# A gated attention and feed-forward block on one core: lead units regrouped over three bank pairs, first loads split, gate and up of two tiles in thirds

## The chip, the cores and the metric

The kernel runs on one core of one Trainium2 chip. A core has five instruction streams: TensorE (PE; its weight loads are listed as PEld), VectorE (DVE), ScalarE (ACT), GpSimd (POOL) and SyncE (SP). Each works through its own list in order and waits on semaphores that the others raise. The metric is the time of one execution in microseconds (us); lower is better.

## The reference

The inputs are x (4 x 256 x 256), a context of the same shape, two gates, and the weights of a gated feed-forward part with 704 hidden columns. Two residual steps are computed:

```python
x = x + tanh(g_xattn[0]) * attention(layernorm(x), ctx, ctx)
x = x + tanh(g_ffn[0]) * ffn(layernorm(x), w_gate_up, w_down)
```

`attention` is causal, with 16 heads of 16 columns and 256 rows in each of the 4 batches. `ffn` rounds to 127 steps (by the largest magnitude of a row) its input, both weights and `h = silu(gate) * up`, and multiplies the rounded `h` by the rounded `w_down`.

## The kernel before, in words

The 1024 rows of x are eight tiles of 128 rows, two tiles to a batch. Every engine's order of work is written out by hand, and semaphores (`s[...]`) carry each result to its reader. The work falls into three stretches.

**Lead (to 21 us).** SyncE's queue loads x batch by batch and then the weights `wgu`; ScalarE's queue loads the context batch by batch and then `wd`. VectorE takes the mean and variance of x (`stats`), GpSimd the power for `rstd`, and `ln` writes the normalised x into `q_pad`, padded to 32 columns a head. GpSimd copies the context into `k_pad` (`k_copy`), likewise padded. TensorE transposes both with matmuls against `ident` (`turn`, with kinds "k", "q" and, for q with its row maxima, "q2"), ScalarE copies the result from the two PSUM banks `ps_t` to `kT` or `qT` (`take`). A first pass of scores (`mask`, `scores`) gives every row's maximum, which VectorE's `row_max` takes from PSUM and puts beside q. The pass has 24 units; a unit is eight heads of a batch's first tile, or four heads of its second tile against the keys of both. The first seven units (`LEAD`) run over three pairs of PSUM banks (`p1_pair`): units 0 and 1, 2 and 3, 4 and 5, then 6. `TURNS` says which transposes follow which step, and `KEEP` how many matmuls on zeros are put ahead of them.

**Slots (21 to 74 us).** Each of 17 slots does a unit of the first pass and a unit of the second pass (`scores_t`, keys by rows, 24 units in all): ScalarE's `exponential`, GpSimd's causal `select`, TensorE's `values`. Weights are scaled, rounded and transposed in between, and the normalised attention output, the residual and the second layernorm of batches 0 and 1 (`normalise`, `residual_1`, `centre`, `scale_x`) are fitted in on VectorE.

**Tail (from 74 us).** The last second-pass units are done by `fill`, batches 2 and 3 go through the same steps, and the feed-forward part runs tile by tile, n = 0 to 7:

- TensorE `gate_up(n)`: 1408 columns into three banks, in steps of 512, 512 and 384;
- VectorE `scale_gu(n)`: PSUM times the weights' scales into `gu` (line 702);
- ScalarE `silu(n)` (503), GpSimd `times_up(n)` (362; VectorE does tile 7, 750);
- VectorE `max_h(n)` (706), and `scale_h(n)`, three small steps (713 to 717);
- ScalarE `round_h(n)` (509; VectorE does tile 7, 756), TensorE `turn_h(n)` (1024), ScalarE `take_h(n)` (516), TensorE `down(n)` (1033);
- ScalarE `scale_y(n)` (523; VectorE from tile 5 on, 724), GpSimd `scale_out` and `residual` (378, 387; VectorE for the last tile, 766), and the store.

`gu`, `hv`, `hw` and `hr` have two buffers each, so `scale_gu(n)` also waits for `times_up(n - 2)`. `gate_up(0)` follows the last `fill`, and VectorE's `scale_gu(0)` stands behind all steps of batch 2. The sum of a matmul on zeros is never read.

## Time and profile before

| | |
|---|---|
| median of 3 runs | 130.91 us (130.84 to 131.86) |
| profiled execution, time | 130.65 us |
| its span, first to last instruction | 128.8 us |
| mean granted TensorE clock | 0.984 |
| busy, share of span | PE 82%, DVE 74%, ACT 59%, POOL 51% |

The span is what the trace's rows cover; 1.85 us of the profiled execution's time lie around it. A busy share says nothing alone: TensorE is the busiest over the span as a whole, but not in each stretch. In a timeline row the first number is the start, the second the length of the instruction or of several alike; "idle" is the engine's wait just ahead of it, with what ended it. The granted clock is given as a share of 2.4 GHz.

### The profile page before, as it was taken

To read this page: it belongs to the slowest core of one execution; us is meant where nothing else is said; L and a number is where in the kernel's file an instruction comes from. 1 tells how busy PE (TensorE), PEld (TensorE's weight loads), DVE (VectorE), ACT (ScalarE), POOL (GpSimd) and SP (SyncE) were. 2 spreads that over 40 slices of the span, in tenths; PEclk is the share of its full clock that TensorE was granted. 3 is DMA by queue.
4 is the path that set the end of the run, shared out by engine and by line. 5 is a ranking of instruction groups with operands and counts; after the bars stand their busy time and mean duration, and the time that the engine had idled before them with its cause. 6 is when DMAs were issued, how large, how long until landed. Compare 5 with 4: busy or idle time off the path is not lost.

```text
span 128.8 us, 3039 instructions
## 1 busy us (share of the span) xinstructions
PE 105.7 (82%) x1206; PEld 64.2 (50%) x1206; DVE 95.1 (74%) x181; ACT 75.6 (59%) x105; POOL 65.3 (51%) x97
## 2 busy tenths in 40 slices
PE   6869999799899989998998787979857567865570
PEld 2448665456577657765664463543523334433240
DVE  6497973899963559891489750499899999999942
ACT  0543312468556926856946458968705687999610
POOL 6758500178868211433111436237315994599960
PEclk9999999999999999999999999999999999999985
DMA  3999500000000000000000000000000001001132
GB/s 82 370 360 366 145 5 0 0 5 0 3 5 0 5 0 3 0 8 0 5 0 0 5 0 0 5 0 0 0 0 0 5 0 41 0 0 43 55 108 81
DMA packets 5325, 5.49 MB, mean 43 GB/s; under 512 B 576, under 2 KB 5056, under 8 KB 5312
## 3 DMA queue, kind: packets, MB, share of 16 engines
q1 hardware_dynamic: 3952, 3.54, 8.6%
q10 hardware_dynamic: 1360, 1.77, 3.9%
q8 instruction: 9, 0.15, 0.5%
q14 instruction: 4, 0.03, 0.1%
HBM read 4.26 MB, written 1.05 MB: 41 GB/s over the span
## 4 chain that ended last, share of the span: by engine, by line
PE 49%; DVE 25%; POOL 9%; ACT 6%; issue 5%; DMA 3%; DVEq 0%; POOLq 0%; ACTq 0%
PE psum L875 16%; DVE q_pad L611 9%; PE psum L827 5%; DVE qT L702 4%; PE psum L912 4%; POOL kT L362 4%; PE psum L862 3%; DMA ctx_sb<-in_ctx_dram 3%; PE psum L889 3%; DVE hmax L706 3%; PE psum L859 3%; DVE x L632 2%; PE psum L818 2%; PE psum L840 2%; ACT probs L457 2%
## 5 line engine op out<-in xcount | busy, mean ns | idle before, releaser
L611 DVE TENSOR_REDUCE q_pad<-psum 128x4 f32<-128x1024 f32 (+1 forms) x24 | 29.1, 1224 | 17.0 <-PE psum L875 16.8
L318 POOL TENSOR_SCALAR_AFFINE_SELECT probs<-probs 128x512 f32<-128x512 f32 (+1 forms) x24 | 18.9, 789 | 39.7 <-ACT probs L457 39.7
L457 ACT ACTIVATE probs<-psum 128x1024 f32<-128x1024 f32 x24 | 24.2, 1024 | 18.8 <-PE psum L889 11.2
L875 PE MATMUL psum<-kT,qT 17*128 17x128 f32 (+1 forms) x256 | 24.1, 341 | 1.0 <-ACT qT L437 0.8
L875 PEld LDWEIGHTS psum<-kT,qT 17*128 17x128 f32 x256 | 16.8, 185 | 7.1 <-issue 6.4
L362 POOL TENSOR_TENSOR kT<-kT,qT 128x704 f32<-128x704 f32 x7 | 11.8, 1681 | 10.7 <-ACT kT L503 10.6
L889 PE MATMUL psum<-qT,kT 17*128 17x256 f32 x128 | 16.3, 402 | 0.8 <-ACT probs L457 0.8
L437 ACT COPY qT<-psum 128x512 f32<-128x512 f32 x16 | 9.1, 586 | 11.2 <-PE psum L827 10.8
L1010 PE MATMUL psum<-w1T,xqT 128*128 128x512 bf16 (+1 forms) x48 | 10.7, 362 | 5.3 <-DVE qT L702 4.5
L702 DVE TENSOR_TENSOR qT<-psum,sw_row 128x1408 f32<-128x1408 f32 x8 | 12.9, 1614 | 0.0
L827 PE MATMUL psum<-ident,q_pad 128*128 128x128 f32 x64 | 9.6, 280 | 1.6 <-issue 0.8
L889 PEld LDWEIGHTS psum<-qT,kT 17*128 17x128 f32 x128 | 10.2, 184 | 1.3 <-ACT probs L457 1.0
L503 ACT ACTIVATE kT<-qT,sx 128x704 f32<-128x704 f32 x8 | 7.0, 880 | 6.0 <-DVE qT L702 6.0
L912 PE MATMUL psum<-probs,k_pad 128*17 128x256 f32 x128 | 10.0, 385 | 0.0
L827 PEld LDWEIGHTS psum<-ident,q_pad 128*128 128x128 f32 x64 | 7.0, 140 | 5.5 <-issue 2.1
L1010 PEld LDWEIGHTS psum<-w1T,xqT 128*128 128x128 bf16 x48 | 4.3, 98 | 10.5 <-DVE qT L702 5.4
L780 PE MATMUL psum<-zeros 128*128 128x512 bf16 x22 | 7.5, 473 | 1.2 <-DVE zeros L561 1.2
L893 PE MATMUL psum<-qT,kT 17*128 17x128 f32 x128 | 8.1, 283 | 0.0
L1033 PE MATMUL psum<-w2T,kT 128*128 128x256 bf16 x48 | 6.9, 283 | 1.2 <-DVE o_sb L724 0.7
L862 PE MATMUL psum<-causal,ident_b 128*128 128x256 bf16 x32 | 6.0, 275 | 2.3 <-DVE q_pad L611 2.2
L706 DVE TENSOR_REDUCE hmax<-kT 128x1 f32<-128x704 f32 x8 | 7.0, 877 | 0.1
L893 PEld LDWEIGHTS psum<-qT,kT 17*128 17x128 f32 x128 | 6.8, 186 | 0.6 <-issue 0.6
(96 smaller groups left out, 195.7 us busy)
## 6 DMA issues: line engine op xcount, KB each, us to landing
wgu_sb<-in_L_ffn_w_gate_up_dram SPq DMA_DIRECT2D x1, 1408.0 KB, 12.2
ctx_sb<-in_ctx_dram ACTq DMA_DIRECT2D x4, 256.0 KB, 5.4
x_sb<-in_x_dram SPq DMA_DIRECT2D x4, 256.0 KB, 5.0
out_dram<-o_sb SPq DMA_DIRECT2D x8, 128.0 KB, 1.7
...
gates<-in_g_ffn_dram SPq DMA_DIRECT2D x1, 0.5 KB, 7.3
```

The costliest lines, as they stand in the source:

```text
L318: pool.affine_select(out=ap, in_=ap, compare_op=ALU.is_ge, fill=0.0, base=0, pattern=[[0, n_blocks], [1, P]], channel_multiplier=-1).then_ ...
L362: pool.tensor_tensor(hw[:, e, :], hv[:, e, :], gu[:, e, I:2 * I], ALU.mult).then_inc(s["hw_made"], 1)
L457: act.activation(probs[:, j % RING, :], p2_pair(j), ACT.Exp, scale=SCALE).then_inc(s["probs_made"], 1)
L611: dve.tensor_reduce(to, ps, AX.X, ALU.max, negate=True).then_inc(s["p1_free"], 1)
L702: dve.tensor_tensor(gu[:, e, :], ps_gu[e], sw1_row[:, :], ALU.mult).then_inc(s["gu_scaled"], 1)
L706: dve.tensor_reduce(hmax[:, n:n + 1], hw[:, n % 2, :], AX.X, ALU.max, apply_absolute_value=True).then_inc(s["hmax_made"], 1)
L827: last = pe.transpose(to[:, c * P:(c + 1) * P], chunk(q_pad, n, c), ident[:, :])
L875: last = pe.matmul(to, rows(qT, row)[:, n, c, :], keys, start=False, stop=(r == 3), skip_group_check=True)
L889: last = pe.matmul(p2_pair(j)[:, g * BANK + i * S:g * BANK + (i + 1) * S], rows(kT, row)[:, QT * b, c, :], rows(qT, row)[:, QT * b:QT * b ...
L893: last = pe.matmul(p2_pair(j)[:, g * BANK + i * P:g * BANK + (i + 1) * P], rows(kT, row)[:, QT * b + 1, i, :], rows(qT, row)[:, QT * b + 1 ...
L912: last = pe.matmul(ps_o[col:col + KC, at:at + S], k_pad[:, QT * b, h, 0:KC], probs[:, j % RING, g * BANK + i * S:g * BANK + (i + 1) * S], ...
L1010: last = pe.matmul(ps_gu[n % 2][:, at:to], xqT[:, n, c, :], w1T[:, c, at:to], start=(c == 0), stop=(c == DT - 1))
```

## The change

- **Loads.** Tile 0 of x comes over SyncE's queue and tile 1 over ScalarE's. ScalarE then issues the context of batches 0 and 1, waits for batch 0, copies it into `k_pad` itself, and only then issues `wd`. The context of batches 2 and 3 goes over SyncE's queue.
- **Lead.** Units 0 and 1, 2, 3 and 4, 5 and 6, with the transposes dealt anew; `stats(2)` ahead of all row maxima; `ln(1)` on GpSimd; paddings, `rstd` and `ident_h` in another order there; 7 + 2 matmuls on zeros instead of 8 + 12.
- **Behind the slots.** Gate and up of tiles 0 and 1 are computed in thirds of 512, 512 and 384 columns, alternately in banks 0 and 1, among the last second-pass units, and VectorE scales each third (`scale_third`). Tiles 2 to 7 are scaled in two halves (`scale_gate`, `scale_up`), and `gu` has three buffers (one of them in the context's room). `scale_h` is parted into `step_h` and `scale_h`.
- **Moves.** `take_o(2)` from ScalarE to VectorE; batch 3's residual from VectorE to GpSimd (`residual_last`), with the gate put into the reciprocal; `centre_last` from GpSimd to ScalarE (Identity with a bias). The last `hr` is shared by ScalarE and VectorE, and the last y has a bank of its own (`ps_y_last`).
- The orders of all engines behind the slots are laid anew, and the matmuls on zeros with them.

```diff
--- before.py
+++ after.py
 TURNS = {
...
-    ("lead", 0): [("k", 2), ("q", 2)],
-    ("lead", 1): [("q2", 0), ("k", 3)],
-    ("lead", 2): [("q", 3)],
-    ("lead", 3): [("q2", 1)],
+    ("lead", 0): [("k", 2)],
+    ("lead", 1): [("q", 2)],
+    ("lead", 2): [("q2", 0), ("k", 3)],
+    ("lead", 3): [("q", 3), ("q2", 1)],
...
-KEEP = {"start": 8, ("lead", 0): 2, ("lead", 1): 3, ("lead", 2): 4, ("lead", 3): 3, ("slot", 16): 2}
+KEEP = {"start": 7, ("lead", 3): 2, ("slot", 16): 2}
...
+    EARLY = 2
+    THIRDS = [(0, BANK), (BANK, 2 * BANK), (2 * BANK, 2 * I)]
...
-        gu = q_room[:, 0:4 * I].rearrange("p (e n) -> p e n", e=2)
+        gu = [q_room[:, 0:2 * I], q_room[:, 2 * I:4 * I], ctx_sb[:, :, :].rearrange("p t d -> p (t d)")[:, 0:2 * I]]
...
+        ps_y_last = banks(3, 1)[:, 0:D]
+
+        ps_zeros = banks(1, 1)
...
         def _(sp):
-            for b in range(B):
+            sp.dma_start(x_sb[:, 0, :], x_t[:, 0, :]).then_inc(s["x_in0"], 16)
+            for b in range(1, B):
                 sp.dma_start(x_sb[:, 2 * b:2 * b + 2, :], x_t[:, 2 * b:2 * b + 2, :]).then_inc(s[f"x_in{b}"], 16)
+                if b > 1:
+                    sp.dma_start(ctx_sb[:, 2 * b:2 * b + 2, :], ctx_t[:, 2 * b:2 * b + 2, :]).then_inc(s[f"ctx_in{b}"], 16)
...
             k_padding(0, 2)
-            k_copy(0)
-            k_copy(1)
+            k_padding(2, 4)
             rstd(0)
-            k_padding(2, T)
+            ln(1)
             k_copy(2)
             rstd(1)
             ln(2)
             k_copy(3)
+            rstd(2)
             ln(3)
+            pool.tensor_scalar(ident_h[:, :], ident[:, :], 1.0, 0.0, ALU.mult, ALU.add).then_inc(s["ident_h_made"], 1)
...
+            k_padding(4, T)
             k_copy(4)
-            rstd(2)
             ln(4)
...
+            def residual_last():
+
+                two = slice(T - QT, T)
+                pool.wait_ge(s["o_taken"], T)
+                pool.tensor_tensor(x1[:, two, :].rearrange("p t d -> p (t d)"), att[:, :, :, :].rearrange("p t h d -> p (t h d)"),
+                                   x_sb[:, two, :].rearrange("p t d -> p (t d)"), ALU.add).then_inc(s["x1_last"], 1)
...
             times_up(0)
             times_up(1)
+            residual_last()
+            times_up(2)
             rstd_x(B - 1)
-            centre_last()
-            times_up(2)
+            times_up(3)
             scale_out(0)
+            times_up(4)
             residual(0)
-            times_up(3)
-            times_up(4)
+            scale_out(1)
             times_up(5)
-            scale_out(1)
+            scale_out(2)
+            times_up(6)
+            scale_out(3)
             residual(1)
-            times_up(6)
...
         def _(act):
-            for b in range(B):
+            act.dma_start(x_sb[:, 1, :], x_t[:, 1, :]).then_inc(s["x_in0b"], 16)
+            for b in range(2):
                 act.dma_start(ctx_sb[:, 2 * b:2 * b + 2, :], ctx_t[:, 2 * b:2 * b + 2, :]).then_inc(s[f"ctx_in{b}"], 16)
+            act.wait_ge(s["ctx_in0"], 16)
+            for n in range(2):
+                act.copy(k_pad[:, n, :, 0:HD], heads(ctx_sb[:, n])).then_inc(s["k_first"], 1)
             act.dma_start(wd_sb[:, :, 0:I], wd_t).then_inc(s["wd_in"], 16)
...
+            def centre_last():
+                act.wait_ge(s["eps2"], B)
+                for t in range(QT):
+                    act.activation(cen[:, T - QT + t], x1[:, T - QT + t], ACT.Identity,
+                                   bias=neg_mean3[:, t:t + 1]).then_inc(s["cen3_made"], 1)
...
             silu(0)
+            take_o(3)
+            silu(1)
+            round_x(2)
+            silu(2)
             take_x_late(2, ps_t[1])
-            silu(1)
             round_h(0)
             take_h(0)
-            silu(2)
+            silu(3)
             round_h(1)
             scale_y(0)
+            centre_last()
             take_h(1)
-            silu(3)
-            round_x(3)
             round_h(2)
-            take_x_late(3, ps_t[0])
             silu(4)
             scale_y(1)
             take_h(2)
+            round_x(3)
+            silu(5)
+            take_x_late(3, ps_t[0])
             round_h(3)
...
             stats(0)
-            ln(0)
-            ln(1)
+            ln_first()
             stats(1)
+            stats(2)
             for k in range(LEAD):
                 row_max(k)
-                if k == 1:
-                    stats(2)
...
+            def scale_third(n, q):
+                at, to = THIRDS[q]
+                c = 3 * n + q
+                dve.wait_ge(s["third_ready"], c + 1)
+                dve.tensor_tensor(gu[n][:, at:to], banks(c % 2, 1, to - at), sw1_row[:, at:to], ALU.mult).then_inc(
+                    s["third_scaled"], 1)
...
+            def take_o(b):
+                dve.wait_ge(s["probs_free"], UNITS * (b + 1))
+                dve.wait_ge(s["o_turned"], QT * b)
+                dve.tensor_copy(oT[:, :, :].rearrange("p o q -> p (o q)"), ps_o).then_inc(s["oT_made"], 1)
+
+            def scale_gate(n):
+                dve.wait_ge(s["gate_ready"], n + 1 - EARLY)
+                after(dve, "hw_made", n - 2)
+                dve.tensor_tensor(gu[n % 3][:, 0:I], ps_gu[n % 2][:, 0:I], sw1_row[:, 0:I], ALU.mult).then_inc(
+                    s["gate_scaled"], 1)
...
             dve.wait_ge(s["w_taken"], W_JOBS)
-            scale_gu(0)
+            scale_third(0, 0)
+            scale_third(0, 1)
+            scale_third(0, 2)
+            scale_third(1, 0)
+            take_o(2)
+            scale_third(1, 1)
+            scale_third(1, 2)
+            normalise(2)
+            residual_1(2)
+            centre(2)
+            scale_gate(2)
+            largest_x(2)
             scales_x(2)
+            scale_up(2)
             normalise(3)
-            residual_1(3)
-            scale_gu(1)
             max_h(0)
+            step_h(0)
             scale_h(0)
+            max_h(1)
+            scale_gate(3)
+            step_h(1)
+            stats_x(3)
+            scale_h(1)
             mean_x(3)
-            scale_gu(2)
-            max_h(1)
-            scale_h(1)
+            max_h(2)
+            scale_up(3)
+            step_h(2)
+            scale_gate(4)
+            scale_h(2)
             largest_x(3)
...
+            scale_gate(6)
+            scale_up(6)
+            max_h(5)
...
-            dve.tensor_scalar(hr[:, 1, 0:I], hw[:, 1, :], qh[:, T - 1:T], ROUND, ALU.mult, ALU.add).then_inc(s["hr_made"], 1)
...
+            dve.tensor_scalar(hr[:, 1, HALF:I], hw[:, 1, HALF:I], qh[:, T - 1:T], ROUND, ALU.mult, ALU.add).then_inc(
+                s["hr_last"], 1)
...
+            def lead(*units):
+
+                for k in units:
+                    n = 2 * (k // UNITS) + P1[k % UNITS][0]
+                    pe.wait_ge(s["qT_made"], n + 1)
+                    pe.wait_ge(s["kT_made"], n + 1)
+                for r in range(4):
+                    for k in units:
+                        scores(k, r)
...
+            lead(0, 1)
+            turn(("lead", 0))
+            lead(2)
+            turn(("lead", 1))
+            mask(3)
+            mask(4)
+            lead(3, 4)
+            turn(("lead", 2))
+            mask(5)
             mask(6)
...
+            lead(5, 6)
             turn(("lead", 3))
...
+            def third(n, q):
+
+                at, to = THIRDS[q]
+                c = 3 * n + q
+                if c < 2:
+                    pe.wait_ge(s["p1_free"], N1)
...
+                else:
+                    pe.wait_ge(s["third_scaled"], c - 1)
...
+            pe.wait_ge(s["probs_made"], 17)
+            fill(17)
+            third(0, 0)
+            turn("end")
+            third(0, 1)
+            third(0, 2)
...
+            fill(18, 19)
+            values(16)
+            third(1, 0)
+            values(17)
+            third(1, 1)
+            third(1, 2)
+            pe.wait_ge(s["probs_made"], 20)
+            fill(20, 21)
+            values(18)
+            pe.wait_ge(s["third_scaled"], 3 * EARLY)
+            turn_o(ps_o2[0], 0).then_inc(s["o_turned"], 1)
+            turn_o(ps_o2[1], 1).then_inc(s["o_turned"], 1)
+            values(19)
...
+            fill(22, 23)
...
+            gate_up(2)
...
             down(4)
-            zeros_for_h(5, 2)
+            work_on_zeros(2, ps_zeros)
+            down(5)
             turn_h(6)
-            down(5)
+            work_on_zeros(2, ps_zeros)
+            down(6)
+            work_on_zeros(2, ps_zeros)
             turn_h(7)
-            down(6)
+            work_on_zeros(2, ps_zeros)
             down(7)
```

## Rows read from the trace of the kernel before

**Rows 1.** The page, part 4: shares of the span in the chain of waits, by engine.

```profile
PE 49%; DVE 25%; POOL 9%; ACT 6%; issue 5%; DMA 3%; DVEq 0%; POOLq 0%; ACTq 0%
```

**Rows 2.** The page, part 2: GB/s moved by the DMA engines, 40 slices of 3.22 us.

```profile
GB/s 82 370 360 366 145 5 0 0 5 0 3 5 0 5 0 3 0 8 0 5 0 0 5 0 0 5 0 0 0 0 0 5 0 41 0 0 43 55 108 81
```

**Rows 3.** Timeline, lead: start, us, engine, line, operation, out<-in, count, idle before.

```profile
2.87 0.54 ACTq L412 DMA_DIRECT2D wd_sb<-in_L_ffn_w_down_dram  x1
...
4.30 0.75 DVE L574 BATCH_NORM_STATS2 bn<-x_sb 128x6 f32<-128x256 f32 x2 [0.97 <-DMA x_sb<-in_x_dram]
...
4.67 0.77 POOL L290 TENSOR_SCALAR k_pad<-ctx_sb 128x256 f32<-128x256 f32 x2 [0.58 <-DMA ctx_sb<-in_ctx_dram]
...
5.91 1.08 ACT L435 COPY kT<-psum 128x512 f32<-128x512 f32 x2 [1.19 <-PE psum L818]
...
6.38 1.92 DVE L585 TENSOR_SCALAR q_pad<-x_sb,neg_mean,rstd 128x256 f32<-128x256 f32 x2 [0.84 <-POOL rstd L296]
...
8.00 1.08 PE L827 MATMUL psum<-ident,q_pad 128*128 128x128 f32 x8 [0.83 <-issue]
...
9.31 1.17 PE L875 MATMUL psum<-kT,qT 17*128 17x128 f32 x32 [0.23 <-ACT qT L437]
```

**Rows 4.** Timeline of VectorE, lead: row maxima.

```profile
10.52 2.36 DVE L611 TENSOR_REDUCE q_pad<-psum 128x8 f32<-128x1024 f32 x2 [1.07 <-PE psum L875]
...
13.93 2.35 DVE L611 TENSOR_REDUCE q_pad<-psum 128x4 f32<-128x1024 f32 x2
...
19.65 1.23 DVE L611 TENSOR_REDUCE q_pad<-psum 128x8 f32<-128x1024 f32 x1 [0.57 <-PE psum L875]
```

**Rows 5.** Windows: stretch, length, busy us (count) of PE, PEld, DVE, ACT, POOL; clock, DMA share, GB/s.

```profile
74.50:88.00 13.50, 11.78 (x176) 6.91 (x180) 6.82 (x19) 10.36 (x13) 6.14 (x8) 1.00 0.01 1
88.00:122.00 34.00, 23.75 (x186) 12.57 (x178) 32.21 (x64) 24.43 (x36) 22.87 (x21) 1.00 0.04 12
122.00:128.80 6.80, 2.50 (x18) 1.48 (x18) 2.59 (x6) 0.49 (x1) 2.35 (x4) 0.70 0.28 96
```

**Rows 6.** Groups from 74 on: line, engine, operation, shapes, count | busy, mean ns | idle.

```profile
L702 DVE TENSOR_TENSOR qT<-psum,sw_row 128x1408 f32<-128x1408 f32 x8 | 12.9, 1614 | 0.0
...
L467 ACT ACTIVATE cen<-cen,qx 128x256 f32<-128x256 f32 x6 | 2.7, 509 | 0.3 <-DVE qx L667 0.2
...
L387 POOL TENSOR_TENSOR o_sb<-o_sb,x 128x256 f32<-128x256 f32 x7 | 5.2, 747 | 1.1 <-DVE o_sb L724 0.7
```

**Rows 7.** Timelines of VectorE, ScalarE and GpSimd, 83 to 100.

```profile
83.69 1.02 DVE L632 SCALAR_TENSOR_TENSOR x<-att,tg,x_sb 128x512 f32<-128x512 f32 x1
...
87.25 1.28 ACT L495 ACT_TABLE_LOAD   x1
...
92.46 2.09 DVE L632 SCALAR_TENSOR_TENSOR x<-att,tg,x_sb 128x512 f32<-128x512 f32 x1
...
98.12 1.67 POOL L362 TENSOR_TENSOR kT<-kT,qT 128x704 f32<-128x704 f32 x1 [4.12 <-ACT kT L503]
...
98.67 1.15 DVE L645 TENSOR_SCALAR rstd<-mv 128x2 f32<-128x2 f32 x1
```

**Rows 8.** Timelines of TensorE and VectorE: one gate and up; the last tile.

```profile
86.58 1.35 PE L1010 MATMUL psum<-w1T,xqT 128*128 128x512 bf16 x6 [0.76 <-ACT probs L457]
...
120.00 0.89 DVE L706 TENSOR_REDUCE hmax<-kT 128x1 f32<-128x704 f32 x1
...
120.52 0.81 PE L1033 MATMUL psum<-w2T,kT 128*128 128x256 bf16 x6
...
121.37 1.08 DVE L756 TENSOR_SCALAR hr<-kT,qh 128x704 f32<-128x704 f32 x1
...
122.50 0.51 PE L1024 MATMUL psum<-ident_h,hr 128*128 128x128 f16 x6 [1.17 <-DVE hr L756]
...
124.47 1.20 PE L1033 MATMUL psum<-w2T,kT 128*128 128x256 bf16 x6 [0.67 <-DVE o_sb L724]
...
126.22 0.42 DVE L766 TENSOR_TENSOR o_sb<-o_sb,x 128x256 f32<-128x256 f32 x1
```

More of the change, by code:

```diff
@@ L736, in _ @@
-            scale_gu(2)
-            max_h(1)
-            scale_h(1)
+            max_h(1)
[3 more added lines that the diff above has]
+            scale_h(1)
+            mean_x(3)
+            max_h(2)
[3 more added lines that the diff above has]
+            scale_h(2)
             largest_x(3)
-            scale_gu(3)
+            scale_up(4)
             scales_x(3)
-            for n in range(2, T - 2):
-                max_h(n)
-                scale_h(n)
-                scale_gu(n + 2)
@@ L746, in _ @@
-            max_h(T - 2)
-            scale_h(T - 2)
+            scale_gate(5)
+            max_h(3)
+            step_h(3)
+            max_h(4)
+            scale_h(3)
+            scale_up(5)
+            step_h(4)
+            scale_h(4)
+            scale_gate(6)
+            scale_up(6)
+            max_h(5)
+            step_h(5)
+            scale_h(5)
+            scale_gate(7)
+            scale_up(7)
+            max_h(6)
+            step_h(6)
+            scale_h(6)
             dve.wait_ge(s["hv_made"], T)
@@ L802, in turn @@
             def turn(step):
-                if step in KEEP:
+                if step in KEEP and step != "start":
                     keep_busy(KEEP[step])
@@ L926, in _ @@
             mask(1)
+            turn("start")
+            mask(2)
             turn("first")
-            for p in range(3):
-                k = 2 * p
-                n = 2 * (k // UNITS) + P1[k % UNITS][0]
-                if p > 0:
-                    mask(k)
-                    mask(k + 1)
-                pe.wait_ge(s["qT_made"], n + 1)
-                pe.wait_ge(s["kT_made"], n + 1)
-                for r in range(4):
-                    scores(k, r)
-                    scores(k + 1, r)
-                turn(("lead", p))
+            lead(0, 1)
[7 more added lines that the diff above has]
+            mask(5)
             mask(6)
-            pe.wait_ge(s["qT_made"], 3)
-            pe.wait_ge(s["kT_made"], 3)
-            for r in range(4):
-                scores(6, r)
+            lead(5, 6)
             turn(("lead", 3))
```

206 lines of the change are left out of this document (103 added, 103 removed).

## The prediction

> **What bounds the kernel now.** I read the chain of waits by engine first, then busy time by stretch, then the timelines of the two stretches that the change touches. The chain [rows 1] is TensorE for 49% and VectorE for 25% of the span: TensorE bounds the 17 slots in the middle, which stay as they are. So only what lies ahead of slot 0 and behind slot 16 can move.
>
> *Lead.* x of batch 0 arrives at 4.30 and its context at 4.67; `ln(0)` and `ln(1)` on VectorE take 1.92 while GpSimd clears `k_pad` beside them; the first scores start at 9.31 [rows 3]. Then seven row maxima run from 10.52 to 20.88, 2.36 a pair (three pairs and a last one) [rows 4], that is 8.3 us of work in 10.4; the rest is `stats(2)`, put between maxima 1 and 2 (12.88 to 13.93), and two short waits for scores, the last 0.57. VectorE sets the pace.
>
> *Tail.* From 74.5 to 88.0 VectorE works 6.82 of 13.5 us, and TensorE 11.78. From 88 to 122 it turns round: VectorE 32.21 of 34, ScalarE 24.43, TensorE 23.75, GpSimd 22.87 [rows 5]. The big item is `scale_gu`, eight times 1.61 [rows 6], all in the full stretch, while 6.7 us of VectorE lie idle just ahead of it. The end, from 122.45 (the last `hr`) to 126.64 (the last add), is a chain of small steps [rows 8].
>
> **The change, part by part.** Its sum is made against the profiled execution, 130.65 us (span 128.8); the median of the runs is 130.91, 0.26 above.
>
> **1. First loads.** Ahead of the context's last byte come both halves of x (256 KB), the context (256 KB) and, on the other queue, up to all of x of batch 1 (256 KB), which in the kernel before came behind. At 360 to 370 GB/s [rows 2] 256 KB are 0.7 us: the context lands 0 to 0.7 us later. I take 0.7, as the two queues advanced side by side before (landings 4.30 and 4.67), so at 5.4. ScalarE now copies k itself: two copies by the 0.5 of its 128x256 operations [rows 6], to 6.3; then the issue of `wd`, 0.54, moved behind its new wait for the context and so ahead of the first `take`: 6.85. The kT copies take 0.55 each [rows 3]: 7.4 and 8.0; q0's transposes wait for the first of them (same bank) and take half of the 1.08 [rows 3], its copy 0.6: scores at 8.6 to 8.7 against 9.31. The x side does not bound: with x no later than now, `ln_first` starts by 6.38 and ends by 7.3 (half of 1.92), and `ln(1)` on GpSimd, even if it runs after it, is ready for q1 behind the second kT copy. Term **-0.5** (bounds +0.3 if `wd` and the copies queue worse, -1.0 if the context is not later).
>
> **2. Lead units.** `stats(2)` (1.05) moves into VectorE's wait ahead of maximum 0. The order 0-1, 2, 3-4, 5-6 over three bank pairs has unit 2 ready under maximum 1; units 3-4 wait for maximum 1 (mask 4), 5-6 for maximum 3 (mask 6): a mask and 1.17 of scores [rows 3], against one maximum (1.18) in hand, leave two waits of 0.25 to 0.5, about as now. Term **-1.3** (bounds -0.6 and -1.8). The last q2 transpose waits for maximum 5, its copy ends with maximum 6: nothing behind it. GpSimd's reordered `rstd(2)`, paddings and k copies end before slot 0, as now. On SP's queue the context of batches 2 and 3 is put ahead of `wgu`: the bytes in all are the same, and slot 0 first reads weights 20 us in; cost 0.
>
> **3. Thirds.** `scale_gu(0)` and `(1)` leave the full stretch: 2 x 1.6 = **-3.2**. In their place six thirds (1.04 ns a column and 0.15 each by the 1408-column row: 0.68, 0.68, 0.55) are 3.8 us, and `take_o(2)`, now on VectorE, about 1.2 by a row maximum of as many columns: 5.0 us into 6.7 us of idle time. On TensorE two tiles of gate and up, 1.35 each [rows 8], go into 1.7 us of idle time, and two zero matmuls go (some 0.4 by a third's share of 1.35); the rest, 0.6, delays attention. The wait for all six thirds ahead of `turn_o` holds `values(19)` and `fill(22, 23)` behind it. Term **+0.6** (bounds 0 and +2).
>
> **4. Batch 3.** `residual_1(3)` took 2.09 beside GpSimd's `times_up(0)`, that of batch 2 1.02 [rows 7]. It becomes a GpSimd add: 1.4 by GpSimd's 0.75 for half the columns [rows 6], behind `times_up(1)`. VectorE's new wait for it has `stats_x(3)` and all later steps of every tile behind it; two maxima and a gate (2.6 us) lie between `normalise(3)` and that wait. **-2.1**, and **+0.5** for two small multiplies with their links (three small steps lie in the 0.48 between `max_h(7)` and `hr` [rows 8]). `mean_x(3)` with its 1.15 us `rstd` step, beside the 1.67 of `times_up(1)` [rows 7], falls into a gap: **-0.9** (bound 0: blocked again). `centre_last` moves from GpSimd to ScalarE, 2 x 0.5, ahead of `take_h(1)`; about 1.2 us are in hand before VectorE reads it.
>
> **5. Gate and up apart.** Six tiles are scaled in twice 0.88 instead of once 1.61, and 0.05 to 0.1 of the extra 0.15 overlaps its neighbour, as two maxima of 1.23 end within 2.36: **+0.6** at the dear end. Silu can start half a step earlier, and three `gu` buffers take the scaling off its wait for `hw`.
>
> **6. Last tile.** Half of `hr` instead of 1.08 [rows 8]: **-0.5**. But GpSimd's output steps (0.75 each [rows 6]) are now packed behind `times_up(6)`, beside VectorE's last product and this `hr`: **+0.4**. That VectorE and GpSimd stop each other here is seen: 1.15 for a step on 128x2 values, 2.09 for 1.02 [rows 7]. The Trainium skill (SBUF — State Buffer, Who interferes with whom) makes it a lock: whoever starts first on the shared port pair holds it for its whole instruction. By that rule both VectorE steps could wait out one GpSimd step each, and the term would be up to +1.5 instead of +0.4; the trace agrees that one of the two waits, and shows on which side it fell in that order only.
>
> **7. End.** y of tile 7 gets a bank of its own, so `down(7)` no longer waits 0.67 for VectorE, and at the full clock it takes the 0.81 of tile 6 instead of 1.20 [rows 8]; in exchange `down(6)` and zeros stand ahead of `turn_h(7)`, +0.4. **-0.8** (bounds -1.1 and +0.4).
>
> **8. New stalls.** Per tile VectorE does 1.66 + 0.83 + 0.48 = 2.97 us (gate and up, maximum less overlap, small steps). Laid out by these rows, `scale_gate(6)`, `max_h(5)`, `max_h(6)` and the last product find their input only 0.2 to 0.35 us early: `take_x_late(3)` leads to `gate_up(6)` and tile 6, and TensorE's new waits on `up_scaled` have `turn_h` and `down` behind them. **+0.6** (bounds 0 and +3).
>
> Sum: -0.5 - 1.3 - 3.2 + 0.6 - 2.1 + 0.5 - 0.9 + 0.6 - 0.5 + 0.4 - 0.8 + 0.6 = **-6.6**; 130.65 - 6.6 = 124.05, told as **124.0**.
>
> **Rivals.**
> A. *The lead gains nothing:* the context on ScalarE's queue comes later still, with two copies and an issue behind it, and maxima wait for scores. For: the queues already run at 370 GB/s. Against: 1.05 us of `stats(2)` leave the row of maxima in any case. 124.0 + 1.8 = 125.8. Chance 0.12.
> B. *The tail turns into a ring of ScalarE and GpSimd:* the thin places of step 8 all give way, 3 us more than counted. For: ScalarE's 24.4 us would now stand in a stretch some 5 us shorter, 85% full. Against: VectorE stays the fullest. 127.0. Chance 0.15.
> C. *Slower: the clock.* The changed lead has 2 zero matmuls instead of 12, and behind 88 TensorE waits more than a microsecond several times. In the last stretch, with 2.50 us busy of 6.8, the granted clock is 0.70 in the mean, partly its lower level of 1.2 GHz, and six matmuls go from 0.81 to 1.20, a factor of 1.48 [rows 5, 8]. At that factor a tile costs TensorE (1.35 + 0.51 + 0.81) x 1.48 = 4.0 against VectorE's 2.97, six tiles +6; the 11.8 busy us ahead of 88 add 5.6: 135.6. It decides from about 15 us at half clock on. Against: 70% busy kept the clock at 1.00 from 88 to 122. Chance 0.06.
> D. *Table loads.* `centre_last` uses Identity, which no row shows; if it needs another table, ScalarE loads twice, 1.28 each [rows 7]: 126.6. Chance 0.03. The Trainium skill (ScalarE: Activation LUTs, Table sets: the hidden batching unit) puts identity into every set, which would make this 0; no run here shows it yet.
> E. *The thirds don't fit:* they run late, or hold attention up by what they save: +3.3 to +6, 127.3 to 130. Chance 0.06.
>
> **How the numbers follow.** The forecast has 0.58, its own range 122.0 to 126.2 (one or two bounds at a time). 80% needs A and most of B beside it: 121.5 to 128.5. One per cent, what a measurement can tell from no change, is 129.6 and 132.2. Faster: 0.58, A's 0.12, D's 0.03 and 0.13 of B, 0.86; same: the rest of B, and E, which ends near 130 where it holds attention up, 0.08; slower: C, 0.06.
>
> **What would show it.** First scores near 8.7 and maximum 6 ending near 19; the slots as long as now; thirds on VectorE between 76 and 83; `normalise(2)` ending at most 1 us later relative to the last slot's maximum; no VectorE step of 2.09 or 1.15 in batch 3; the last `hr` some 4 us earlier beside that maximum; one table load behind 70. Wrong would be a clock of 0.5 ahead of the last 5 us, VectorE idle for over 3 us behind the thirds, or scores later than 9.3.

## The result, and the profile after

The changed kernel takes **127.13 us** (median of 4 runs, 126.82 to 129.54) against 130.88 for the kernel before on the same chip: ratio **0.9728, 95% interval 0.9677 to 0.9779**, some 3.6 us less. The execution of 129.54 us, at a mean granted clock of 0.946, is left out of the ratio, and so are executions like it below. The profiled execution took 126.82 us, with a span of 124.4 and a mean granted clock of 0.973. Against the profiled execution of before the span is 4.4 us shorter and the time 3.83: what lies around the span is 2.42 us instead of 1.85. In the other executions of this study it lies between 1.7 and 2.9 for the kernel before as well, so the steps are compared within the span. The profiled execution of before is itself not quite typical: its clock fell at the end (0.70 in the last line of [rows 5], 0.984 in the mean), while 30 of the other 42 executions of that kernel, run beside the experiments, have a mean clock of 0.99 or more, nearly all of them with a span of 128.2 to 128.6 us. Some 0.4 us of the 4.4 are therefore not the change's.

The page of the changed kernel first: granted clock in 40 slices of 3.11 us, and the chain of waits by engine.

```profile
PEclk9999999999999999999999999999997569999999
...
PE 54%; DVE 30%; ACT 9%; issue 5%; ACTq 0%; DVEq 0%
```

GpSimd, 9% of the chain in [rows 1], is gone from it, and VectorE has gone from 25% to 30%. The clock has a hole in slices 31 to 33 that the kernel before does not have; there it fell only in the last two slices.

The lead (timeline as in [rows 3, 4]: start, us, engine, line, operation, idle before):

```profile
3.53 0.75 DVE L607 BATCH_NORM_STATS2 bn<-x_sb 128x6 f32<-128x256 f32 x2 [0.21 <-DMA x_sb<-in_x_dram]
...
5.36 0.40 ACT L429 COPY k_pad<-ctx_sb 128x256 f32<-128x256 f32 x1 [1.83 <-DMA ctx_sb<-in_ctx_dram]
5.37 0.37 ACTq L430 DMA_DIRECT2D wd_sb<-in_L_ffn_w_down_dram  x1
...
6.70 1.07 ACT L453 COPY kT<-psum 128x512 f32<-128x512 f32 x2 [0.62 <-PE psum L908]
...
8.87 1.17 PE L967 MATMUL psum<-kT,qT 17*128 17x128 f32 x32 [0.38 <-ACT qT L455]
...
10.06 3.49 DVE L644 TENSOR_REDUCE q_pad<-psum 128x8 f32<-128x1024 f32 x3 [0.74 <-PE psum L967]
...
13.99 2.36 DVE L644 TENSOR_REDUCE q_pad<-psum 128x4 f32<-128x1024 f32 x2 [0.44 <-PE psum L967]
...
17.02 2.36 DVE L644 TENSOR_REDUCE q_pad<-psum 128x4 f32<-128x1024 f32 x2 [0.67 <-PE psum L967]
```

x is there 0.77 us earlier than in [rows 3] and the context about 0.7 later, as forecast (5.36 for the first copy; forecast 5.4). ScalarE's queue issues `wd` while ScalarE already copies, so the issue costs nothing on the path. First scores at 8.87 (9.31 before). The maxima now run 3, 2, 2 with waits of 0.44 and 0.67; the seventh ends at 19.38 (20.88 before).

The tail by stretch (columns as in [rows 5]; the first two lines are the stretches shown there):

```profile
74.50:88.00 13.50, 12.68 (x190) 6.95 (x191) 10.81 (x20) 9.91 (x14) 6.52 (x8) 1.00 0.01 1
88.00:122.00 34.00, 24.01 (x158) 13.34 (x160) 30.50 (x75) 24.07 (x38) 22.78 (x21) 0.90 0.08 28
...
88.00:94.93 6.93, 3.34 (x20) 1.74 (x20) 6.65 (x15) 4.19 (x7) 3.35 (x2) 1.00 0.00 0
94.93:101.75 6.82, 5.67 (x21) 2.73 (x22) 6.65 (x19) 3.55 (x6) 4.18 (x4) 0.50 0.01 2
101.75:118.78 17.03, 12.74 (x102) 7.68 (x103) 15.62 (x39) 15.84 (x26) 14.10 (x15) 1.00 0.08 26
```

VectorE does 10.81 us ahead of 88 instead of 6.82: the thirds found their room. Behind it comes the new thing. From 88.00 to 94.93 VectorE is "busy" for 6.65 us while TensorE does 3.34, and from 94.93 to 101.75 TensorE runs at the lower of its two levels. The timeline of VectorE, GpSimd, TensorE and ScalarE there:

```profile
74.49 1.95 DVE L738 TENSOR_TENSOR qT<-psum,sw_row 128x512 f32<-128x512 f32 x3
...
81.59 0.26 DVE L655 RECIPROCAL rden<-psum 128x16 f32<-128x16 f32 x1 [0.76 <-PE psum L875]
...
84.78 1.09 POOL L327 TENSOR_SCALAR_AFFINE_SELECT probs<-probs 128x1024 f32<-128x1024 f32 x1 [1.67 <-ACT probs L475]
84.96 0.94 DVE L687 TENSOR_SCALAR rstd<-mv 128x2 f32<-128x2 f32 x1
...
86.13 1.28 ACT L512 ACT_TABLE_LOAD   x1
...
88.48 3.35 POOL L373 TENSOR_TENSOR kT<-kT,qT 128x704 f32<-128x704 f32 x2 [0.51 <-ACT kT L521]
88.97 1.20 DVE L706 TENSOR_TENSOR amp<-cmax,rstd 128x2 f32<-128x2 f32 x1
90.21 1.64 DVE L707 TENSOR_SCALAR sx<-amp 128x2 f32<-128x2 f32 x1
...
93.04 0.24 DVE L655 RECIPROCAL rden<-psum 128x16 f32<-128x16 f32 x1
...
94.07 0.40 PE L885 MATMUL psum<-ident_h,cen 128*128 128x128 f16 x4 [2.43 <-DVE att L658]
...
97.73 2.55 PE L1090 MATMUL psum<-w1T,xqT 128*128 128x512 bf16 x6
...
99.33 0.16 DVE L687 TENSOR_SCALAR rstd<-mv 128x2 f32<-128x2 f32 x1
...
100.08 1.49 PE L1118 MATMUL psum<-w2T,kT 128*128 128x256 bf16 x6
...
101.60 0.47 ACT L547 ACTIVATE qT<-psum,sh 128x256 f32<-128x256 f32 x1 [1.28 <-PE psum L1118]
101.97 0.89 ACT L533 ACTIVATE cen<-x,neg_mean 128x256 f32<-128x256 f32 x2
...
102.90 0.69 DVE L699 TENSOR_REDUCE cmax<-cen 128x2 f32<-128x512 f32 x1 [0.72 <-ACT cen L533]
...
115.25 1.24 DVE L836 TENSOR_TENSOR kT<-kT,qT 128x704 f32<-128x704 f32 x1
```

The same steps of batch 2 in the kernel before, on VectorE (GpSimd runs nothing from 89.24 to 92.33 there):

```profile
89.79 0.15 DVE L664 TENSOR_TENSOR amp<-cmax,rstd 128x2 f32<-128x2 f32 x1
89.98 0.17 DVE L665 TENSOR_SCALAR sx<-amp 128x2 f32<-128x2 f32 x1
```

Three things are to be read here. First, two steps of `scales_x(2)`, lines 706 and 707, take 1.20 and 1.64 us for 128x2 values. The same two take 0.15 and 0.17 in batch 2 of the kernel before. They stand beside `times_up(0)` and `(1)` on GpSimd, and their ends fit: 88.97 + 1.20 = 90.17 is where the first of the two products ends (88.48 + half of 3.35 = 90.16), and 90.21 + 1.64 = 91.85 is where the second ends (91.83). VectorE shows as busy, but by these ends it is held until GpSimd's instruction is over. Below, this is called the lock. Second, TensorE, which waits for `normalise(3)` behind these steps, idles 2.43 ahead of `turn_x(2)`, and behind that gap `gate_up(4)` takes 2.55 at half clock instead of 1.35. Third, through `down(0)` and `scale_y(0)` ScalarE's `centre_last` comes late, and VectorE waits 0.72 for it at 102.90.

Cut at six marks (end of maximum 6, end of maximum 23, starts of `normalise(2)` and `(3)`, end of the last `hr`, end of the last add), the two spans compare thus; the forecast's terms are sorted into the same stretches (+0.1 is one tile's share of step 5). The marks on VectorE that no line above shows, first of the kernel before (three), then of the changed one, whose last `hr` ends on ScalarE at 118.78 and whose last add ends at 122.17:

```profile
73.22 1.23 DVE L611 TENSOR_REDUCE q_pad<-psum 128x4 f32<-128x1024 f32 x1 [0.67 <-PE psum L875]
...
82.32 0.26 DVE L622 RECIPROCAL rden<-psum 128x16 f32<-128x16 f32 x1 [6.24 <-PE psum L788]
...
91.08 0.26 DVE L622 RECIPROCAL rden<-psum 128x16 f32<-128x16 f32 x1 [0.47 <-PE psum L788]
...
71.62 1.23 DVE L644 TENSOR_REDUCE q_pad<-psum 128x4 f32<-128x1024 f32 x1 [0.67 <-PE psum L967]
```

| stretch, us | before | after | change | forecast |
|---|---|---|---|---|
| start to maximum 6 | 20.88 | 19.38 | -1.50 | -1.8 |
| to maximum 23 (the slots) | 53.57 | 53.47 | -0.10 | 0 |
| to `normalise(2)` | 7.87 | 8.74 | +0.87 | +0.6 |
| to `normalise(3)` | 8.76 | 11.45 | +2.69 | +0.1 |
| to the end of the last `hr` | 31.37 | 25.74 | -5.63 | -4.7 |
| to the end of the last add | 4.19 | 3.39 | -0.80 | -0.8 |
| sum | 126.64 | 122.17 | -4.47 | -6.6 |

Five of six stretches came within a us of the forecast; the fourth missed it by 2.6.

### The profile page after: what moved, and what is told of

It reads as the page before. It is cut to its first block, busy times and chain, and to the rows that moved or that the text cites. A ratio compares the mean times of both kernels' runs of the same rounds, so it can differ in the third digit from the quotient of the medians.

```text
span 124.4 us, 3022 instructions
## 1 busy us (share of the span) xinstructions
PE 104.1 (84%) x1183; PEld 64.1 (52%) x1194; DVE 95.0 (76%) x193; ACT 75.8 (61%) x109; POOL 64.1 (52%) x97
## 3 DMA queue, kind: packets, MB, share of 16 engines
q10 hardware_dynamic: 960, 1.38, 3.2%
HBM read 4.26 MB, written 1.05 MB: 43 GB/s over the span
## 4 chain that ended last, share of the span: by engine, by line
PE 54%; DVE 30%; ACT 9%; issue 5%; ACTq 0%; DVEq 0%
PE psum L967 16%; DVE q_pad L644 10%; PE psum L919 4%; PE psum L954 3%; PE psum L1004 3%; PE psum L951 3%; PE psum L981 3%; DVE hmax L759 3%; PE psum L1090 3%; PE psum L867 3%; PE psum L932 2%; PE psum L1118 2%; PE psum L908 2%; PE psum L1083 2%; PE psum L1009 2%
## 5 line engine op out<-in xcount | busy, mean ns | idle before, releaser
L967 PE MATMUL psum<-kT,qT 17*128 17x256 f32 (+1 forms) x256 | 24.1, 341 | 1.1 <-ACT qT L455 1.1
L981 PEld LDWEIGHTS psum<-qT,kT 17*128 17x128 f32 x128 | 10.2, 184 | 0.7 <-ACT qT L455 0.3
L373 POOL TENSOR_TENSOR kT<-kT,qT 128x704 f32<-128x704 f32 x5 | 8.4, 1679 | 3.2 <-ACT kT L521 2.1
L1090 PE MATMUL psum<-w1T,xqT 128*128 128x512 bf16 (+1 forms) x34 | 9.1, 402 | 0.8 <-ACT xqT L436 0.8
L1070 PE MATMUL psum<-zeros 128*128 128x512 bf16 x17 | 5.8, 420 | 2.1 <-ACT kT L540 1.6
L1118 PEld LDWEIGHTS psum<-w2T,kT 128*128 128x128 bf16 x48 | 4.5, 104 | 4.5 <-ACT kT L540 2.9
L527 ACT ACTIVATE hr<-kT,qh 128x704 f32<-128x704 f32 x7 | 6.2, 880 | 1.1 <-DVE qh L772 1.1
L540 ACT ACTIVATE kT<-psum 128x768 bf16<-128x768 f16 x7 | 5.6, 806 | 1.5 <-PE psum L1107 1.5
```

The source lines that it names most:

```text
L967: last = pe.matmul(to, rows(qT, row)[:, n, c, :], keys, start=False, stop=(r == 3), skip_group_check=True)
L981: last = pe.matmul(p2_pair(j)[:, g * BANK + i * S:g * BANK + (i + 1) * S], rows(kT, row)[:, QT * b, c, :], rows(qT, row)[:, QT * b:QT * b ...
L1090: last = pe.matmul(ps_gu[n % 2][:, at:to], xqT[:, n, c, :], w1T[:, c, at:to], start=(c == 0), stop=(c == DT - 1))
L1118: last = pe.matmul(ps_y_last if n == T - 1 else ps_y, hqT[:, n % 2, c * P:(c + 1) * P], w2T[:, c, :], start=(c == 0), stop=(c == IC - 1), ...
```

## The experiments

All ratios are to the kernel before, run beside it on the same chip, with 95% intervals.

**1. The lead alone.** The kernel before with the changed loads, lead units and GpSimd order; everything behind the slots as before.

```
 lead(0, 1); lead(2); lead(3, 4); lead(5, 6)   # changed lead, loads
 ...                                           # slots and tail of before
```

> The kernel before with the change's lead alone (loads, k copies, order of units, stats(2), ln(1)); everything behind the slots as before. Theory 1: the two halves of the change add up, and the lead's part passes through the slots whole: maximum 6 ends at 19.4 as in the changed kernel, the slots take as long as before, the span is 1.5 to 1.6 us shorter: ratio to the kernel before 0.988. Rival: the slots or the tail take the lead's gain back (work that waits for something fixed in time, such as the weights): 0.995 to 1.0.

Measured: 128.74 us, 0.9861 [0.9836, 0.9887]. First scores at 8.61, maximum 6 ends at 19.13. What the lead wins passes whole through the slots. From the end of maximum 23 to the last add the trace has 51.8 us, 52.2 before: the order of work there is unchanged, but `down(7)` takes 0.82 us instead of the 1.20 of [rows 8], since the clock did not fall ahead of it.

**2. The order alone.** The changed order of units and `stats(2)`, with the loads of before.

```
+            stats(2)
             for k in range(LEAD):
                 row_max(k)
-                if k == 1:
-                    stats(2)
```

> The kernel before with the lead's new order of units and transposes, stats(2) ahead of all maxima and fewer matmuls on zeros, but with its own loads, k copies on GpSimd and both ln on VectorE. Theory 1 (two terms as forecast): first scores stay at 9.3 (up to 0.4 more or less by when the clock rises), maximum 6 ends 1.1 to 1.3 us earlier than before, ratio to the kernel before 0.990 to 0.992, so that the loads are worth 0.4 to 0.5 of the lead's 1.8. Rival: the new order needs the earlier k and q: units wait for kT and qT instead, gain under 0.5 us, 0.996 or more.

Measured: 129.60 us, 0.9922 [0.9894, 0.995], so about 1.0 us for the order, and 0.8 for the loads as the difference to experiment 1. Its trace shows less of the gain than was expected: first scores come at 9.72, 0.41 later than before, as the first transposes of k take 1.86 us instead of 1.09, and maximum 6 ends only 0.64 earlier. From the start of maximum 0 to the end of maximum 6 that trace has 9.32 us, the changed kernel 9.32 too, the kernel before 10.36: the 1.05 us of `stats(2)` left the row of maxima and nothing took their place.

**3. Is it the lock?** `scales_x(2)` in the changed kernel does each step but the reciprocal column by column, on 128x1 values, with its second operand as a scalar read from memory: more instructions, the same arithmetic.

```
+if b == 2:
+    for c in (slice(QT * b, QT * b + 1), slice(QT * b + 1, QT * b + 2)):
+        last = dve.tensor_scalar(amp[:, c], cmax[:, c], rstd2[:, c], None, ALU.mult)
 ...                               # the other steps alike; batches 0, 1, 3:
 dve.tensor_tensor(amp[:, two], cmax[:, two], rstd2[:, two], ALU.mult)
```

> The changed kernel, with scales_x(2) alone done column by column: the steps on 128x2 values become pairs of steps on 128x1 values with a scalar from memory, 8 small steps instead of 4. Theory 1 (lock): the steps of 1.20 and 1.64 us in the changed kernel waited out times_up(0) and times_up(1) on GpSimd; 128x1 steps with such a scalar do not wait (the 128x1 steps of scale_h beside times_up took 0.21 before). scales_x(2) goes from 3.3 us to 1.6 or less, normalise(3) starts 1.7 to 2.3 earlier, TensorE's wait ahead of turn_x(2) falls from 2.43 below 1, the clock stays at 1.00 behind it, and the time falls by 2 to 3 us against the changed kernel: ratio to the kernel before 0.950 to 0.957. Rival 1: the long steps waited for something else: they stay long, 0.973. Rival 2: VectorE is not the bound there: steps short, time within 0.4 us, 0.970 to 0.973.

Measured: 124.42 us, **0.9511 [0.9475, 0.9547]**. GpSimd, VectorE and TensorE in its timeline:

```profile
88.03 3.36 POOL L374 TENSOR_TENSOR kT<-kT,qT 128x704 f32<-128x704 f32 x2 [0.52 <-ACT kT L522]
88.53 0.33 DVE L710 TENSOR_SCALAR amp<-cmax,rstd 128x1 f32<-128x1 f32 x2
88.90 0.34 DVE L713 TENSOR_SCALAR sx<-amp,eps_row 128x1 f32<-128x1 f32 x2
89.27 0.17 DVE L715 RECIPROCAL rsx<-sx 128x2 f32<-128x2 f32 x1
...
91.94 0.40 PE L902 MATMUL psum<-ident_h,cen 128*128 128x128 f16 x4 [0.76 <-DVE att L660]
...
95.33 1.35 PE L1107 MATMUL psum<-w1T,xqT 128*128 128x512 bf16 x6
...
101.95 1.44 DVE L726 TENSOR_TENSOR qx<-rstd,rsx 128x2 f32<-128x2 f32 x1
```

The products of GpSimd stand where they stood (15.6 us behind the end of maximum 23 in both traces), and the steps beside them take 0.17 each. The wait of TensorE ahead of `turn_x(2)` falls from 2.43 to 0.76, the clock stays at 1.00 and `gate_up(4)` takes 1.35. From maximum 23 to the last add the tail is 47.8 us instead of 49.3. This version beats both kernels. One step of `scales_x(3)` is still held in it (1.44).

**4. The lock, from GpSimd's side.** In the changed kernel GpSimd waits for `scales_x(2)` ahead of `times_up(0)`.

```
+            pool.wait_ge(s["qx_made"], 3)
             times_up(0)
```

> The changed kernel, with one wait more: GpSimd starts times_up(0) only when scales_x(2) is done. Theory 1 (lock): the steps of scales_x(2), their form unchanged, take 0.15 to 0.35 each, 0.9 us together instead of 3.3, and normalise(3) comes 2 us earlier; times_up(0) and (1) start 1.2 us later, which max_h(0), behind normalise(3), just about covers. Time 1 to 2.5 us below the changed kernel: ratio 0.954 to 0.965. Rival: the steps are long for another reason: they stay at 3.3 us and times_up is late besides: 0.975 to 0.985.

Measured: 124.86 us, 0.9573 [0.9541, 0.9605]. VectorE and GpSimd, whose products now start at 89.34:

```profile
88.50 0.16 DVE L707 TENSOR_TENSOR amp<-cmax,rstd 128x2 f32<-128x2 f32 x1
88.69 0.17 DVE L708 TENSOR_SCALAR sx<-amp 128x2 f32<-128x2 f32 x1
...
89.34 3.31 POOL L373 TENSOR_TENSOR kT<-kT,qT 128x704 f32<-128x704 f32 x2 [1.85 <-DVE qx L710]
...
90.33 0.72 DVE L658 TENSOR_SCALAR rden<-rden,tg 128x16 f32<-128x16 f32 x1
...
91.71 0.97 DVE L658 TENSOR_SCALAR rden<-rden,tg 128x16 f32<-128x16 f32 x1
```

The same instructions as in the changed kernel, 128x2 wide, take 0.16 and 0.17 once nothing runs on GpSimd. The lock finds other steps, the two multiplies of the reciprocal (0.72 and 0.97 instead of 0.23). In its trace the tail takes 48.3 us, 0.4 more than in experiment 3; the intervals of the two overlap.

**5. Is it the width or the scalar?** Experiment 3 with constants in the instruction instead of a scalar read from memory, where a step has one.

```
-dve.tensor_scalar(sx[:, c], amp[:, c], 1.0 / QMAX, eps_row[:, 0:1], ALU.mult, ALU.max)
+dve.tensor_scalar(sx[:, c], amp[:, c], 1.0 / QMAX, QUANT_EPS, ALU.mult, ALU.max)
```

> As the kernel whose scales_x(2) was split into steps on 128x1 values, but the floor of the scale and the factor of eps_sx stand in the instruction again instead of being read from memory. If it is the one-column shape that keeps a step from being held beside times_up(0) and (1), all these steps take 0.16 to 0.2 us each, scales_x(2) takes about 1.5 us and the time is 124.0 to 125.0. If it is that every scalar is read from memory, the two sx steps (factor and floor both in the instruction) are held: one of them takes 1 us or more, scales_x(2) takes 2.5 to 4 us and the time is 125.5 to 127.5.

Measured, in one run: 124.04 us.

```profile
85.12 0.93 DVE L687 TENSOR_SCALAR rstd<-mv 128x2 f32<-128x2 f32 x1
...
89.50 0.22 DVE L711 TENSOR_SCALAR sx<-amp 128x1 f32<-128x1 f32 x2
```

Two steps on one column take 0.22 together beside `times_up(0)`, while the 128x2 `rstd` step with constants is still held by a `select`. For these steps it is the one column that keeps them out of the lock, and not where the scalar comes from. The clock fell in this execution too, to a mean of 0.54 from 95 to 98, so the gain of experiments 3 to 5 is not owed to a clock that stays up.

**6. Columns everywhere.** Experiment 3 for `scales_x(3)` as well, and for the `rstd` step of batches 2 and 3.

```
-                if b == 2:
+                if b >= 2:
```

> As e2_x_columns, and also scales_x(3) and the rstd step of mean_x of batches 2 and 3 column by column. Theory 1 (lock): the 0.93 us step beside select(22) and the 1.44 us step beside times_up(3) go to 0.33 each, 1.7 us less on VectorE; some of it turns into waits for TensorE and ScalarE: 1.0 to 1.7 us below e2_x_columns, ratio to the kernel before 0.938 to 0.944. Rival: VectorE no longer bounds in e2_x_columns: steps short, time as there, 0.949 to 0.952.

Measured: 124.38 us, 0.9532 [0.9488, 0.9576]: no gain over experiment 3, against what was expected. Its trace is of an execution of 127.18 us, 2.8 above the median, so it can't say why the median did not fall. In it the steps that are split take 0.33 a pair, but one multiply of the reciprocal takes 1.24 beside `times_up(1)`, and VectorE waits 0.55 for `centre_last`.

**7. Zeros in the gap.** In the changed kernel 24 small matmuls on zeros behind `gate_up(3)`, to hold the clock.

```
             gate_up(3)
+            for _ in range(24):
+                pe.matmul(banks(5, 1)[:, 384:512], zeros[:, 0:P], zeros[:, 0:P], ...)
```

> The changed kernel, with 24 small matmuls on zeros (128 columns, into free columns of a bank) between gate_up(3) and the wait ahead of turn_x(2), where TensorE waited 2.43 us and the granted clock fell to 0.5 from 94.9 to 101.8. Theory 1 (the clock costs): the clock stays at 1.00; gate_up(4) takes 1.35 instead of 2.55 and down(0) 0.81 instead of 1.49; scale_y(0) and with it centre_last come 1.5 us earlier, VectorE's 0.72 wait ahead of largest_x(3) goes, and the time falls by 0.7 to 1.2 us: ratio 0.964 to 0.968. Rival (VectorE covers it): clock and matmuls as said, time within 0.3 us: 0.971 to 0.974. Rival 2: zeros do not hold the clock: 0.973 with the clock as it was.

Measured: 125.91 us, 0.9649 [0.9596, 0.9702]. In its trace the clock still falls, to 0.50, but only from 97.15 to 100.56. The interval overlaps that of the changed kernel. Inconclusive by itself. Nor was the execution whose clock stayed up the faster one: that with a mean clock of 1.00 took 126.54 us, three with 0.986 took 125.05 to 125.28 us.

**8. Zeros in both gaps.** 40 small ones there, and 7 large instead of 2 ahead of `turn_h(0)`.

```
-            work_on_zeros(2, ps_t[0])
+            work_on_zeros(7, ps_t[0])
             turn_h(0)
```

> The changed kernel with 40 small matmuls on zeros in the wait ahead of turn_x(2) and 7 instead of 2 large ones ahead of turn_h(0). Theory 1 (the clock costs): the granted clock is 1.00 from the lead to the end, gate_up(4) takes 1.35 and down(0) 0.81, VectorE's wait ahead of largest_x(3) goes; 0.7 to 1.2 us below the changed kernel: 0.963 to 0.968. Rival (VectorE covers it): clock at 1.00 and time within 0.3 us: 0.970 to 0.974. Rival 2: the seven large matmuls are themselves late for turn_h(0): no gain.

Measured: 126.23 us, 0.9676 [0.9629, 0.9722]. TensorE, GpSimd and VectorE:

```profile
97.31 1.35 PE L1090 MATMUL psum<-w1T,xqT 128*128 128x512 bf16 x6
...
103.69 1.67 POOL L373 TENSOR_TENSOR kT<-kT,qT 128x704 f32<-128x704 f32 x1 [0.24 <-ACT kT L521]
103.92 1.45 DVE L709 TENSOR_TENSOR qx<-rstd,rsx 128x2 f32<-128x2 f32 x1
```

The clock stays at 1.00, `gate_up(4)` takes 1.35 and VectorE no longer waits for `centre_last`. But `scales_x(3)` now arrives beside `times_up(3)` and one of its steps takes 1.45 instead of 0.16. From maximum 23 to the last add the trace has 49.5 us, the changed kernel 49.3. So the fall of the clock and the wait behind it go together, and what its absence freed was lost to another wait on the lock. The interval overlaps that of the changed kernel here too.

**9. The residual back on VectorE.** Batch 3's residual as before, right behind `normalise(3)`, without the two multiplies.

```
             normalise(3)
+            dve.wait_ge(s["o_taken"], T)
+            dve.scalar_tensor_tensor(out=x1[:, T - QT:T, :]..., in0=att..., scalar=tg[:, 0:1], in1=x_sb..., ...)
             max_h(0)
...
             times_up(1)
-            residual_last()
```

> The changed kernel with batch 3's residual back on VectorE, directly behind normalise(3), and without the two small multiplies. Theory 1 (term 4 as forecast, 2.1 taken away and 0.5 put in): 1.6 us slower than the changed kernel, ratio to the kernel before 0.985. Theory 2 (the 2.09 were half a wait for times_up(0), and in the changed kernel normalise(3) comes after times_up(1)): the step takes 0.75 to 1.05, 0.25 to 0.55 more than the multiplies: 0.975 to 0.977. Rival: GpSimd's add was holding stats_x(3) up: same or faster, 0.970 to 0.973.

Measured: 126.32 us, 0.9665 [0.9614, 0.9715]: no dearer than the changed kernel. VectorE, in the trace of an execution of 129.21 us:

```profile
97.51 0.75 DVE L797 SCALAR_TENSOR_TENSOR x<-att,tg,x_sb 128x512 f32<-128x512 f32 x1
```

The step takes 0.75, not the 2.09 of [rows 7]; GpSimd's pair of products ended 2.6 us ahead of it.

**10. No thirds.** The changed kernel with gate and up of tiles 0 and 1 done whole behind batch 2.

```
-            third(0, 0) ... third(1, 2)           # among the last units
-            gate_up(2)
+            gate_up(0)                            # and so on; tiles 2, 3 later
```

> The changed kernel, but gate and up of tiles 0 and 1 are computed and scaled whole, as the other tiles are, behind batch 2 instead of in thirds among the last second-pass units. Theory 1 (the thirds pay what the prediction's step 3 says): VectorE gets two tiles of about 0.88 + 0.88 us back into its full stretch, 3.5 us, and the attention part gets back the 0.88 us by which normalise(2) now starts later behind the last slot's maximum (8.75 there, 7.87 in the kernel before). Time about 127.1 + 3.5 - 0.9 = 129.7 us, ratio to the kernel before 0.988 to 0.996, normalise(2) starting 7.8 to 8.1 us behind the last slot's maximum. Theory 2 (VectorE's waits in the changed tail are so many that the two tiles fit into them): 127 to 128, ratio 0.970 to 0.980. Theory 3 (the delay of attention has another cause, not the thirds): normalise(2) still starts 8.5 us or more behind that maximum.

Measured: 131.28 us, 0.9976 [0.993, 1.0022]. VectorE:

```profile
82.16 0.26 DVE L655 RECIPROCAL rden<-psum 128x16 f32<-128x16 f32 x1 [2.02 <-PE psum L873]
...
91.37 1.65 DVE L657 TENSOR_SCALAR rden<-rden,tg 128x16 f32<-128x16 f32 x1
...
100.75 0.89 DVE L749 TENSOR_TENSOR qT<-psum,sw_row 128x704 f32<-128x704 f32 x1 [1.04 <-PE psum L1088]
```

Maximum 23 ends at 74.05 here, so `normalise(2)` starts 8.11 behind it, 8.74 with the thirds: they cost attention 0.63 us. Without them the kernel is 3.2 us slower than with them (0.9976 - 0.9728, times 130.3), a little more than the 2.6 expected. The comparison isn't clean to the last us, because the later schedule meets the lock at other steps (1.65 at a multiply, none at `scales_x(2)`, but 0.88, 0.66 and 1.38 at `scales_x(3)`: by lengths 5.6 us in all, 4.5 in the changed kernel) and a half clock too (1.04 of waiting for `gate_up`). That the thirds won nothing is not what the runs say, but how much of the 3.2 is theirs alone stays open by a us or two.

## Why the prediction was right, and where it was wrong

The forecast was faster, 124.0 with a range of 121.5 to 128.5; the time lies in that range, at some 55% of the forecast move, but outside the forecast's own 122.0 to 126.2. It is nearest to rival B's 127.0, whose mechanism did not come (below): that the stalls stayed within the range is luck, as they came at a place that the prediction had not looked at. Of its signs two failed: the last `hr` comes 2.1 us earlier beside maximum 23, not 4, and the clock of 0.5 ahead of the last 5 us, named as a sign of being wrong, was there from 94.93 to 101.75. By steps:

- **Steps 1 and 2 (lead, -1.8): right.** -1.50 by the trace, about -1.8 by the ratio of experiment 1, split roughly as forecast (order 1.0, loads 0.8, forecast 1.3 and 0.5). Rival A is out.
- **Step 3 (thirds, -3.2 and +0.6): right** as far as experiment 10 can tell, and by the +0.87 ahead of `normalise(2)`, of which the thirds are 0.63. Rival E is out. The thirds stand at 74.5 to 80.8, a little earlier than the 76 to 83 forecast.
- **Step 4 (batch 3): the sum came, the reason was off.** The 2.09 step is gone, the `rstd` step takes 0.16 and the multiplies cost 0.26 each. But experiment 9 shows no gain from the move to GpSimd: the 2.09 was 0.75 of work and 1.34 of lock, and the lock would have left that step anyway, because `times_up(0)` and `(1)` now run earlier.
- **Step 5 (+0.6): right.** `scale_gate` and `scale_up` follow each other every 0.80 us, together 1.60; in the kernel before the step behind `scale_gu` starts 1.53 to 1.55 after it (107.37 to 108.90). That is 0.06 a tile, about +0.4 for six, inside the 0.3 to 0.6 that the prediction's 0.05 to 0.1 a tile allow.
- **Step 6 (last tile): right.** `hr` in halves is ready 0.46 us sooner, and the last product takes 1.24 instead of 0.88 (+0.36 for the forecast +0.4).
- **Step 7 (end, -0.8): half of it.** The end is 0.80 shorter between the two profiled executions, but 0.39 of that is the clock at which `down(7)` ran: experiment 1, with the end unchanged and a mean clock of 1.000, has 3.83 us there, so the change is worth 0.44. Its terms as given, -0.67, -0.39 and +0.4, add up to -0.66, not -0.8.
- **Step 8 (new stalls, +0.6, bounds 0 and +3): the failed step.** It looked for them at `scale_gate(6)`, `max_h(5)`, `max_h(6)` and the last product. Apart from the last product these have at most 0.15 of idle time. The stalls came at `scales_x(2)`, 1.05 + 1.47 = 2.5 us of lock, with 0.72 behind them for `centre_last`: 3.2 us in place of 0.6, above the dear bound. Experiments 3 to 5 show the lock as the cause: with it gone from that one place the kernel is at 0.9511, 124.4 us, which is the forecast of 124.0 but for 0.4. That it comes so near is in part luck: a step of `scales_x(3)` still loses 1.28 us there (1.44 for 0.16), against gains that the sum did not have.
- **A gain that the sum did not have.** The fifth stretch came out 0.9 us better than forecast. Some 0.7 of that are the maxima and small steps: with `scale_h` parted and its pieces laid among other steps, those of eight tiles take 10.2 us from start to start instead of 10.9.

The rows needed for step 8 were there. In [rows 7] two VectorE steps were long beside `times_up`; the prediction booked both as gains when they lost their neighbours and did not ask where `times_up(0)` and `(1)` went. With the thirds ready early, `silu(0)` and `(1)` run at 87.54 and 89.20 instead of 91.39 and 97.16, and GpSimd starts the pair at 88.48, in the midst of `scales_x(2)`. By lengths against the free ones, VectorE lost 3.7 us to the lock before (0.27 and 1.34 at the residuals, 0.86 at `centre(2)`, 0.99 at `rstd`, 0.22 at `scales_x(3)`) and 4.5 after (0.77 at `rstd`, 0.89 at `centre(2)`, 1.05 and 1.47 at `scales_x(2)`, 0.36 at the last product). The lock was not removed, it was moved.

The Trainium skill (SBUF — State Buffer, Who interferes with whom) says more than the prediction drew from it. A product with both inputs in SBUF meets, at the shared read port, a GpSimd instruction that reads SBUF, an operation with a scalar does so where it can run in a mode that uses two ports, one with at most one input in SBUF outside these modes does not, and a reduction never does. The traces agree on each: 128x2 steps held (1.20, 1.64, 0.94), products out of PSUM 0.88 or 0.89 throughout, maxima 0.87 to 0.89 throughout. The Trainium skill (VectorE: DVE Perf Modes, Mode 2×_2P) asks an even extent for that mode, or odd and equal ones on both sides; a single column was not held in experiments 3 and 5. Which of the page's modes a step ran in, no trace shows.

**Rival C in small.** The clock fell in the stretch behind 88, as C had it, but not for as long as C needed: 6.82 us at half clock instead of 15. Ahead of the fall TensorE was busy 3.34 of 6.93 us. Work on zeros in the gaps kept the clock up (experiment 8); the 0.72 us that this freed was lost again to the lock. In experiment 5 the clock also fell, and cost no wait for `centre_last` on VectorE. So the price of the fall is not settled; no run was clearly faster for a clock that stayed up.

**Rival B** (a ring of ScalarE and GpSimd) is out by time: the fifth stretch is shorter than forecast, not 3 us longer, and VectorE's waits in it are 0.72 and 0.15. ScalarE is as full as VectorE there, though, with 15.84 against 15.62 of the last 17.03 us up to the last `hr`. **Rival D** is out: one table load behind 70, at 86.13, and `centre_last` with Identity takes 0.89 for two tiles. The Trainium skill (ScalarE: Activation LUTs, Table sets: the hidden batching unit) has identity in every set; the trace agrees.

Left open is why experiment 6 wins nothing over experiment 3, and what the fall of the clock costs.
